# Scores issued two key blocks ahead in a causal attention loop, and the head's epilogue split in two

### What does this kernel compute?

```python
def reference(x, Wq, bq, Wkv, bkv, Wo, Wc, bc, W1, b1, W2, b2):   # x: (32, 2048, 1024)
    # attention: 8 heads of 128, one shared K and V head
    q = (x @ Wq + bq).reshape(32, 2048, 8, 128)
    k, v = split(x @ Wkv + bkv, 128)
    q = transpose(q, (0, 2, 1, 3)) + pe;  k = k + pe            # sinusoidal positions
    scores = einsum('bhqd,bkd->bhqk', q, k) / sqrt(128)
    probs = softmax(where(causal, scores, min))
    attn = einsum('bhqk,bkd->bhqd', probs, v)
    x = layernorm(x + merge_heads(attn) @ Wo)
    # feed-forward: in each group of 32 tokens, each of 32 experts x 4 sets takes the token
    # with the largest logit, applies relu(t @ W1 + b1) @ W2 + b2, and adds it back there
    perm = (logits == max(logits, over the tokens of the group))
    ...
    return layernorm(x + ffn(x))
```

### What does the change do?

The loop over key blocks is cut into functions. On TensorE's list the scores of blocks 0 and 1 now come first, and the scores of block kc + 2 stand behind the P*V of block kc. The normalisation of a head (reciprocals and ScalarE's four instructions) stays at the head's end on VectorE's and ScalarE's lists and writes to a buffer of its own, pTn; the head's transposes stand behind the first two scores of the next head. The last head of a query block is finished as before. SBUF for attention grows by 1,024 bytes a partition. The arithmetic is the same.

```diff
--- before.py
+++ after.py
@@ -103,14 +103,15 @@
 
     rpn = at("rpn", [128, 64 * 256], BF16, r3)
 
-    sz_attn = T * 2 + NT * 132 * 2 + 2 * 1024 + H * 512 * 2
+    sz_attn = T * 2 + NT * 132 * 2 + 3 * 1024 + H * 512 * 2
     sz_r4 = max(sz_attn, 32 * 256 * 2)
     r4 = bump(sz_r4)
     kT = at("kT", [128, T], BF16, r4)
     vS = at("vS", [128, NT * 132], BF16, r4 + T * 2)
     pT = [at(f"pT{i}", [128, 512], BF16, r4 + T * 2 + NT * 132 * 2 + i * 1024)
           for i in range(2)]
-    atT = at("atT", [128, H * 512], BF16, r4 + T * 2 + NT * 132 * 2 + 2 * 1024)
+    pTn = at("pTn", [128, 512], BF16, r4 + T * 2 + NT * 132 * 2 + 2 * 1024)
+    atT = at("atT", [128, H * 512], BF16, r4 + T * 2 + NT * 132 * 2 + 3 * 1024)
     w_2t = [at("w_2t_0", [128, 32 * 256], BF16, r4)] * 2
 
     r5 = bump(max(2 * 1024 * 4, 2048 * 4))
@@ -323,77 +324,105 @@
         mk_wo = inc("gpsimd", "sGW", 16, lambda e: e.dma_start(out=w_o, in_=dwo))
 
         for qb in range(NQB):
-            for h in range(H):
-                kcmax = (qb + 1) * 4
-                exp_m = {}; pv_m = {}; mask_m = {}
-                for kc in range(kcmax):
-                    ping = kc % 2
-                    gwait("tensor", ("ps", ping))
-                    if kc >= 2:
-                        wait("tensor", exp_m[kc - 2])
-                    sv = inc("tensor", "sPE", 1, lambda e, kc=kc, ping=ping, h=h, qb=qb: e.matmul(
-                        pp_s[ping][:, :], kT[:, kc * 128: kc * 128 + 128],
-                        qT[:, h * T + qb * 512: h * T + qb * 512 + 512],
-                        start=True, stop=True))
-                    wait("scalar", sv)
-                    gwait("scalar", ("pT", ping))
-                    ev = inc("scalar", "sACT", 1, lambda e, ping=ping: e.activation(
-                        out=pT[ping][:, :], in_=pp_s[ping][:, :], func=AF.Exp,
-                        bias=c_negC, scale=cfg.SCALE))
-                    exp_m[kc] = ev
-                    gset(("ps", ping), ev)
-                    j = kc - 4 * qb
-                    if j >= 0:
-                        wait("vector", ev)
-                        mv = inc("vector", "sDVE", 1, lambda e, ping=ping, j=j: e.tensor_tensor(
-                            pT[ping][:, :], pT[ping][:, :],
-                            c_zl[:, j * 512: j * 512 + 512], ALU.mult))
-                        mask_m[kc] = mv
-                        wait("tensor", mv)
-                    else:
-                        wait("tensor", ev)
-                    if kc == 0:
-                        gwait("tensor", ("pv", 0)); gwait("tensor", ("pv", 1))
-                    pvl = None
-                    for sub in range(4):
-                        bank = pp_pv[sub // 2]; colo = (sub % 2) * 129
-                        pvl = inc("tensor", "sPE", 1, lambda e, bank=bank, colo=colo,
-                                  ping=ping, sub=sub, kc=kc, kcmax=kcmax: e.matmul(
-                            bank[:, colo: colo + 129],
-                            pT[ping][:, sub * 128: sub * 128 + 128],
-                            vS[:, kc * 132: kc * 132 + 129],
-                            start=(kc == 0 and sub % 2 == 0), stop=(kc == kcmax - 1),
-                            skip_group_check=True))
-                    pv_m[kc] = pvl
-                    gset(("pT", ping), pvl)
-                wait("vector", pv_m[kcmax - 1])
+            epi = {"pv_last": None}
+            def emit_scores(h, kc, exp_m):
+                ping = kc % 2
+                gwait("tensor", ("ps", ping))
+                if kc >= 2:
+                    wait("tensor", exp_m[kc - 2])
+                return inc("tensor", "sPE", 1, lambda e, kc=kc, ping=ping, h=h, qb=qb: e.matmul(
+                    pp_s[ping][:, :], kT[:, kc * 128: kc * 128 + 128],
+                    qT[:, h * T + qb * 512: h * T + qb * 512 + 512],
+                    start=True, stop=True))
+            def emit_exp(h, kc, sv, exp_m, mask_m):
+                ping = kc % 2
+                wait("scalar", sv)
+                gwait("scalar", ("pT", ping))
+                ev = inc("scalar", "sACT", 1, lambda e, ping=ping: e.activation(
+                    out=pT[ping][:, :], in_=pp_s[ping][:, :], func=AF.Exp,
+                    bias=c_negC, scale=cfg.SCALE))
+                exp_m[kc] = ev
+                gset(("ps", ping), ev)
+                j = kc - 4 * qb
+                if j >= 0:
+                    wait("vector", ev)
+                    mv = inc("vector", "sDVE", 1, lambda e, ping=ping, j=j: e.tensor_tensor(
+                        pT[ping][:, :], pT[ping][:, :],
+                        c_zl[:, j * 512: j * 512 + 512], ALU.mult))
+                    mask_m[kc] = mv
+            def emit_pv(h, kc, kcmax, exp_m, mask_m):
+                ping = kc % 2
+                if kc in mask_m:
+                    wait("tensor", mask_m[kc])
+                else:
+                    wait("tensor", exp_m[kc])
+                if kc == 0:
+                    gwait("tensor", ("pv", 0)); gwait("tensor", ("pv", 1))
+                pvl = None
+                for sub in range(4):
+                    bank = pp_pv[sub // 2]; colo = (sub % 2) * 129
+                    pvl = inc("tensor", "sPE", 1, lambda e, bank=bank, colo=colo,
+                              ping=ping, sub=sub, kc=kc, kcmax=kcmax: e.matmul(
+                        bank[:, colo: colo + 129],
+                        pT[ping][:, sub * 128: sub * 128 + 128],
+                        vS[:, kc * 132: kc * 132 + 129],
+                        start=(kc == 0 and sub % 2 == 0), stop=(kc == kcmax - 1),
+                        skip_group_check=True))
+                gset(("pT", ping), pvl)
+                return pvl
+            def emit_epilogue_pre(h):
+                wait("vector", epi["pv_last"])
+                gwait("vector", ("rs",))
                 rv = None
                 for sub in range(4):
                     bank = pp_pv[sub // 2]; colo = (sub % 2) * 129
                     rv = inc("vector", "sDVE", 1, lambda e, bank=bank, colo=colo, sub=sub:
                              e.reciprocal(rs[:, sub: sub + 1], bank[:, colo + 128: colo + 129]))
                 wait("scalar", rv)
-                gwait("scalar", ("pT", 0))
+                gwait("scalar", ("pTn",))
                 nm = None
                 for sub in range(4):
                     bank = pp_pv[sub // 2]; colo = (sub % 2) * 129
                     nm = inc("scalar", "sACT", 1, lambda e, bank=bank, colo=colo, sub=sub:
-                             e.activation(out=pT[0][:, sub * 128: sub * 128 + 128],
+                             e.activation(out=pTn[:, sub * 128: sub * 128 + 128],
                                           in_=bank[:, colo: colo + 128],
                                           func=AF.Identity, scale=rs[:, sub: sub + 1]))
                 gset(("pv", 0), nm); gset(("pv", 1), nm)
-                wait("tensor", nm)
+                gset(("rs",), nm)
+                epi["nm"] = nm
+            def emit_epilogue_tensor(h):
+                wait("tensor", epi["nm"])
                 gwait("tensor", ("tr",))
                 tv = None
                 for sub in range(4):
                     tv = inc("tensor", "sPE", 1, lambda e, sub=sub: e.transpose(
                         pp_tr[:, sub * 128: sub * 128 + 128],
-                        pT[0][:, sub * 128: sub * 128 + 128], c_ident))
-                gset(("pT", 0), tv); gset(("pT", 1), tv)
+                        pTn[:, sub * 128: sub * 128 + 128], c_ident))
+                gset(("pTn",), tv)
                 wait("vector", tv)
                 av = inc("vector", "sDVE", 1, lambda e, h=h: e.tensor_copy(
                     atT[:, h * 512: h * 512 + 512], pp_tr[:, :]))
                 gset(("tr",), av)
+                epi["av"] = av
+            for h in range(H):
+                kcmax = (qb + 1) * 4
+                exp_m = {}; mask_m = {}
+                sv = emit_scores(h, 0, exp_m)
+                emit_exp(h, 0, sv, exp_m, mask_m)
+                if kcmax > 1:
+                    sv = emit_scores(h, 1, exp_m)
+                    emit_exp(h, 1, sv, exp_m, mask_m)
+                if h > 0:
+                    emit_epilogue_tensor(h - 1)
+                for kc in range(kcmax):
+                    epi["pv_last"] = emit_pv(h, kc, kcmax, exp_m, mask_m)
+                    nxt = kc + 2
+                    if nxt < kcmax:
+                        sv = emit_scores(h, nxt, exp_m)
+                        emit_exp(h, nxt, sv, exp_m, mask_m)
+                emit_epilogue_pre(h)
+            emit_epilogue_tensor(H - 1)
+            av = epi["av"]
             wait("tensor", mk_wo)
             wait("tensor", av)
             for t4 in range(4):

```

### Where does the old version spend its time?

One profiled execution on the slowest core, in us unless ns is written; L12 is line 12 of the kernel. 1 busy time (PEld: TensorE's weight loads), 2 busy tenths in 40 slices (PEclk: granted clock), 3 DMA queues, 4 the chain that ended last, 5 costly groups with the idle time before them and its releaser, 6 DMA issues.

```text
span 7006.4 us, 65333 instructions; the slowest of 8 cores (6982.1 to 7006.4 us)
## 1 busy us (share of the span) xinstructions
PE 3108.4 (44%) x20304; PEld 1551.6 (22%) x20304; DVE 1442.3 (21%) x3690; ACT 1866.2 (27%) x3808; POOL 28.8 (0%) x55
## 2 busy tenths in 40 slices
PE   4444444722444444473254444446325444445632
PEld 2122212410212221241021222134102122213310
DVE  2110013322211001332221110143222111014222
ACT  0333333212123333321203333322120233332212
POOL 0000000000000000000000000000000000000000
PEclk8555555555755555555575555555557555555555
DMA  4000002164400000216430000021643000002164
GB/s 76 12 12 1 12 6 49 30 129 104 85 12 12 1 12 7 49 29 134 108 76 12 12 6 7 7 49 34 135 114 63 13 12 9 4 8 47 43 131 115
DMA packets 164758, 311.53 MB, mean 44 GB/s; under 512 B 4291, under 2 KB 135507, under 8 KB 157140
## 3 DMA queue, kind: packets, MB, share of 16 engines
q1 hardware_dynamic: 153620, 204.07, 11.5%
q0 software_dynamic: 10816, 103.30, 8.7%
HBM read 309.98 MB, written 100.66 MB: 59 GB/s over the span
## 4 chain that ended last, share of the span: by engine, by line
PE 43%; ACT 21%; DMA 14%; issue 11%; DVE 10%; ACTq 1%; DVEq 0%; SPq 0%; POOL 0%; POOLq 0%
ACT pT L340 13%; PE pp_pv L361 11%; PE pp_s L334 8%; DMA rpe<-rp_scratch 6%; DMA rp_scratch<-rpn 5%; PE pp_s L557 4%; PE pp_w L411 4%; PE pp_s L279 3%; DVE pT L348 3%; DMA w_kv<-wkv 2%; ACT pT L381 2%; PE pp_s L604 2%; PE pp_s L524 2%; ACT x2b L513 1%; PE pp_pv L644 1%
## 5 line engine op out<-in xcount | busy, mean ns | idle before, releaser
L361 PE MATMUL pp_pv<-vS,pT 128*128 128x129 bf16 x5120 | 757.4, 303 | 1608.4 <-ACT pT L340 817.6
L340 ACT ACTIVATE pT<-pp_s,c_negC 128x512 bf16<-128x512 f32 x1280 | 882.3, 689 | 1915.2 <-PE pp_s L334 1913.8
L361 PEld LDWEIGHTS pp_pv<-vS,pT 128*128 128x128 bf16 x5120 | 450.2, 127 | 2319.3 <-issue 2319.3
L334 PE MATMUL pp_s<-qT,kT 128*128 128x512 bf16 x1280 | 803.7, 628 | 0.0
L348 DVE TENSOR_TENSOR pT<-pT,c_zl 128x512 bf16<-128x512 bf16 x512 | 217.8, 425 | 2502.3 <-ACT pT L340 2502.3
L644 PE MATMUL pp_pv<-c_b,pmT 128*128 128x256 bf16 x256 | 95.5, 373 | 801.0 <-DMA rpe<-rp_scratch 789.0
L279 PE MATMUL pp_s<-xT,w_q 128*128 128x512 bf16 x1024 | 230.7, 390 | 416.2 <-DMA w_kv<-wkv 416.2
L557 PE MATMUL pp_s<-gq,w 128*32 128x64 bf16 x4096 | 367.4, 383 | 16.3 <-ACT gq L535 11.3
L618 ACT CAST rpn<-pp_s 128x256 bf16<-128x256 f32 x256 | 95.5, 373 | 865.1 <-PE pp_pv L604 800.5
L411 PE MATMUL pp_w<-w_o,atT 128*128 128x512 bf16 x1024 | 260.6, 413 | 87.4 <-DVE x L417 74.6
L658 DVE TENSOR_TENSOR x<-x,pp_pv 128x256 f32<-128x256 f32 x256 | 107.8, 421 | 870.6 <-PE pp_pv L651 870.6
(11 more groups left out here) (89 smaller groups left out, 3046.0 us busy)
## 6 DMA issues: line engine op xcount, KB each, us to landing
rp_scratch<-rpn SPq DMA_DIRECT2D x16, 4096.0 KB, 24.9
rpe<-rp_scratch SPq DMA_DIRECT2D x32, 2048.0 KB, 20.5
xtile<-x SPq DMA_DIRECT2D x64, 512.0 KB, 3.7
w<-w POOLq DMA_DIRECT2D x16, 2048.0 KB, 15.4
w_2t<-w2t POOLq DMA_DIRECT2D x16, 2048.0 KB, 26.6
y<-x SPq DMA_DIRECT2D x64, 512.0 KB, 5.7
xT<-xT POOLq DMA_DIRECT2D x4, 4096.0 KB, 29.6
w_q<-wq POOLq DMA_DIRECT2D x4, 2048.0 KB, 40.4
```

The source lines that it names most:

```text
L334: sv = inc("tensor", "sPE", 1, lambda e, kc=kc, ping=ping, h=h, qb=qb: e.matmul(pp_s[ping][:, :], kT[:, kc * 128: kc * 128 + 128], qT[:, h ...
L340: ev = inc("scalar", "sACT", 1, lambda e, ping=ping: e.activation(out=pT[ping][:, :], in_=pp_s[ping][:, :], func=AF.Exp, bias=c_negC, scal ...
L361: ping=ping, sub=sub, kc=kc, kcmax=kcmax: e.matmul(bank[:, colo: colo + 129], pT[ping][:, sub * 128: sub * 128 + 128], vS[:, kc * 132: kc ...
```

### How long did it take before?

| | before |
|---|---|
| time, median of 3 runs | 7011.86 us (7005.74 to 7012.9) |
| profiled execution | 7008.1 us, span 7006.4 us, all cores 6982.1 to 7006.4 |
| granted clock of TensorE, cores | 0.560 to 0.562 |
| busy: TensorE / ScalarE / VectorE | 44% / 27% / 21% |
| exp of the scores (L340), 1280 instructions | 882.3 us |
| scores (L334), 1280 / P*V (L361), 5120 matmuls | 803.7 / 757.4 us |

### Did it help?

The kernel now needs 22.5% less time.

| | before | after |
|---|---|---|
| time, median of 8 runs | 7010.37 us (7005.74 to 7012.9) | 5427.53 us (5414.62 to 5457.95) |
| ratio, 95% interval | | 0.7749 (0.7733 to 0.7766) |
| profiled execution | 7008.1 us, span 7006.4 us | 5408.4 us, span 5406.9 us |
| granted clock of TensorE, cores | 0.560 to 0.562 | 0.648 to 0.654 |
| attention without the output projection | 3223 us | 1606 us |

The last four rows are worked out from the start times of the slowest core's trace: a query block's attention runs from 0.8 us before its first exp to 0.5 us after the start of its last copy to atT; a pair is the distance from one exp to the exp two blocks on, with a clock given only where every scores matmul in between ran at it. An open pair is one in which no block is masked before the second exp. All of the gain lies in attention; the rest is 18 us longer.

What follows compares the result with a forecast made beforehand. It took attention to be bound by one serial chain, 2.00 us per key block, with no engine full. Saving 47 us x 32 heads = 1,510 us gave 5,500; clock gain and overlap losses nearly cancelling, it predicted 5,460 us, range 5,230 to 5,690.

Steps and rivals of the forecast that it cites:

- The bound: In attention, neither TensorE nor ScalarE is full; one serial chain of scores, exp and P*V takes 2.00 us per key block.
- The pace afterwards: In attention's key-block loop, a pair of blocks takes 2.0 us, a masked pair 2.52, as both engines have room.
- The antiphase of the prediction: In attention, the chains of even and odd key blocks run in antiphase; imperfect antiphase and queue collisions lose some tenths a pair.
- The head's end: Between heads, last P*V to next first P*V falls from 4.85 us to about 3.25, the exp queueing behind four normalisations.
- The sum: Attention per head over its four query blocks falls from 98 us to 51; 47 x 32 heads saves 1,510 us.
- The clock: TensorE, over 80% occupied, may get the high clock; this gain and losses from imperfect overlap nearly cancel.
- The figure for a clock held high throughout: With the high clock held throughout, a pair would take about 1.5 us and the kernel 5,200.
- The other side: In attention, in-order queues keep both chains in lock step: pairs stay 4 us, kernel about 7,140 us; slower given 0.02.

### Why was the prediction right?

The forecast was 5,460 us, within 5,230 to 5,690; measured were 5,428, 22.5% less than before. The main cause is that two chains of key blocks run at the same time: a pair of open (unmasked) key blocks, from one exp to the exp two blocks on, takes 1.59 to 2.2 us instead of 4.01, so attention fell from 3223 us to 1606. With the look-ahead alone (each head's end put back ahead of the next head's scores) the kernel took 5610.9 us, 1410 of the 1583 us.

**The bound.** The prediction said that neither TensorE nor ScalarE was full before, and that one chain set the pace: scores, exp, P*V, next scores, 2.00 us a block. Right: the exps still take 690 ns each, and 1565 us of ScalarE's idle time ahead of them went.

**The pace afterwards.** It said that each chain keeps its steps, so a pair takes 2.0 us at the low clock, because the scores of block kc + 2 stand behind the P*V of block kc. The trace shows exps of one chain 2.00 us apart, with those of the other between them. It also shows what the sum left out. At a head's start both exps come back to back, 0.6 us apart, but TensorE spends 0.86 us a block at the low clock, so the second chain is pushed back once per head; and the head's first P*V starts 0.36 us behind its exp and not 0.14. Open pairs at the low clock that begin with a head's first, second and third block have medians of 2.23, 2.52 and 2.00 us. Four in five of the pairs that lie wholly at the low clock begin in these blocks, which is why the median of them all is 2.23 us. The antiphase of the prediction held only roughly: at the high clock the exps come 0.6 and 1.0 us apart in turn. That this tie, scores behind P*V, was the limit is shown by cutting it: with the scores ahead of the P*V and four exp buffers the pair fell from 1.59 to 1.47 us at the high clock, the masked pair from 2.12 to 1.47, and the kernel to 5200.2 us. Even there, at the high clock, the chain of exp, scores and the waits between them set the pace, and not ScalarE.

**The head's end.** It said that the time from a head's last P*V to the next head's first, 4.85 us, would become about 3.25, as the next exp queues behind the four normalisations. Measured: 3.15 us at the shortest and 3.36 at the median of 112. The change of the head's end alone, without the look-ahead, took 167 us off (6853.6 us); with the 1410 us of the look-ahead alone that is 1577 of 1583 us, so the two are nearly independent.

**The sum.** Predicted per head, for the query blocks of 4, 8, 12 and 16 key blocks: 7.1, 10.6, 14.6 and 18.6 us; measured 7.56, 11.03, 14.12 and 17.47. The short blocks were too low, the long ones too high, and the total, 50.9 against 50.2 us, came out right. For the kernel before the sum had 98 us and the trace has 100.7. Of this 1.6 us are a slip: a head of 8 or more key blocks has four steps into a masked block ahead of its end, and the sums fit only three. For 8 key blocks 3 x 2.00 + 4 x 2.52 + 4.85 is 20.9 us and not 20.4, where the trace has 21.2; the same 0.5 us is missing for 12 and 16. So the saving that the sum gave, 1,510 us, was some 100 us short of the 1617 us by which attention fell.

**The clock.** It said that a fuller TensorE may be granted the high clock, and that this and the imperfect overlap would nearly cancel. Both are there: 57% of the scores matmuls ran at the high clock, and the short query blocks stayed slower than the sum. That they cancel was assumed and not worked out, so the last step, from 5,500 to 5,460 with 5,428 measured, was partly luck; the mechanism and the size of the main term were worked out and hold. The figure for a clock held high throughout was too generous: 5,200 us were given, and with one extra matmul per block, into a bank that nobody reads, which kept 95% of the scores matmuls at the high clock, the kernel took 5329.4. It had put a pair at 1.5 us there where 1.59 was measured, and it did not work out the masked pairs, 2.12 us at the high clock.

**The other side.** The way to a slower kernel, both chains held in lock step on the in-order queues, did not occur in any pair: the longest open pair in the trace is 2.81 us and the longest masked one 3.33, where the medians before were 4.01 and 5.07.

**Clock or overlap.** That the clock rose with the change could be taken for the cause. It is not: the kernel before, filled with three extra matmuls per block until 81% of its scores matmuls ran at the high clock, took 6600.3 us, 420 less than without. The changed kernel with one extra matmul per block took 5329.4. So with the clock high for most of attention on both sides, the overlap is worth 1271 us. What it is worth with the clock low on both sides was not measured.

### What carries over to other kernels?

When every engine has idle time in a loop and the chain of waits runs through all of them, write down the chain's steps with their gaps, then count how many chains the buffers and the order on each in-order queue allow at once: the new period is the chain divided by that number, unless an engine's own work per step is more. The tie that is left after such a change is read in the same way, by which instruction stands ahead of which on the queue. Count the steps one by one over a whole head: a masked step left out, and the start of a head, where the chains are not yet apart, were the errors here. What a fuller TensorE does to its clock was a second, smaller term here, which extra matmuls into an unread bank can measure by themselves.

### What did the runs show of the hardware?

The clock rose and fell within a head. In the changed kernel the scores matmul took 0.63 us at 561.93, and 0.38 us from 563.88 on, in open blocks where TensorE had hardly paused. At the head's end TensorE was idle for 1.65 us, and behind it the four P*V matmuls still took 0.39 us at 575.88 and 576.33, but 0.59 at 577.47:

```profile
563.08 0.63 PE L333 MATMUL pp_s<-qT,kT 128*128 128x512 bf16 x1
...
563.88 0.38 PE L333 MATMUL pp_s<-qT,kT 128*128 128x512 bf16 x1
...
576.33 0.39 PE L365 MATMUL pp_pv<-vS,pT 128*128 128x129 bf16 x4
...
577.47 0.59 PE L365 MATMUL pp_pv<-vS,pT 128*128 128x129 bf16 x4 [0.54 <-ACT pT L341]
```

Only two levels appear in steady stretches, 379 and about 630 ns for 128x512. The Trainium skill, in "TensorE: Matmul & The Clock Gate", section "Single matmul latency", gives (398 + N)/2.4 for the high level, which is 379 ns for N = 512 and agrees with the trace, and (219 + N)/1.2 for the low one, 609 ns, where the trace has up to 634; the measured duration decides.

An extra matmul that fits the gap cost nothing: at the high clock one more 128x512 per block left the open pairs that begin with a head's ninth to eleventh block at a median of 1.59 us, with TensorE giving it 0.21 us of its queue (540.72 scores, 540.94 extra, 541.15 P*V in that run's timeline), and the kernel became faster, since the clock stayed up. Where it did not fit it cost: in the few open pairs of that run that lie wholly at the low clock the median was 2.57 us instead of 2.23.

The hand-over to TensorE was longer the more semaphore waits stood on its list directly ahead of the matmul, also where only the last of them was still open. From the end of the last ScalarE instruction waited for to the start of the matmul the medians in the kernel before are 0.14 us for the P*V within a head (one wait), 0.25 us for the transposes (two) and 0.36 us for a head's first P*V (three: its exp and both PSUM banks); the changed kernel has the same, and the 0.25 us ahead of the scores with the tie cut fits two waits. No run changed the number of waits alone, so that they are the cause is inferred from this pattern.
